# Bias of the linear half of the experts: from a clip with shifted bounds and a GpSimd addition to a bf16 product in PSUM

## What was changed

The linear half's bias plus one is now split into three bf16 parts, as the bias of the second product was, and both are kept as nine rows in the same columns of the weights. After each of the two products of H2, a bf16 product of these rows with a block of ones (three ones rows out of 128) adds b + 1 in PSUM. The clip is then one instruction over 256 columns with constant bounds -6 and 8, and GpSimd only multiplies. At the start there are two more selections on GpSimd and three small bias stores instead of one.

```diff
-        ones3 = sb("ones3", [P, P], BF16)
+        ones = sb("ones", [P, BIASES, P], BF16)
...
-                        sp.dma_start(b2_d.rearrange("c (p j) -> p c j", p=P), b2_parts[:, :, :]).then_inc(bias_out, 16)
-                        sp.wait_ge(bias_out, 16)
+                        for r in range(BIASES):
+                            sp.dma_start(b_d[PARTS * r:PARTS * (r + 1), :].rearrange("c (p j) -> p c j", p=P),
+                                         b_parts[:, :, r, :]).then_inc(bias_out, 16)
+                        sp.wait_ge(bias_out, 16 * BIASES)
...
                         pool.wait_ge(halves_read, 2 * (a + 1))
-                        for c in range(2):
-                            at = slice(P * c, P * (c + 1))
-                            nc.gpsimd.tensor_scalar(lin[:, a % HBUF, at], lin[:, a % HBUF, at],
-                                                    chosen[:, a % WBUF, LIN_B + c:LIN_B + c + 1], None,
-                                                    ALU.add).then_inc(lin_biased, 1)
-                        pool.wait_ge(lin_biased, 2 * (a + 1))
                         nc.gpsimd.tensor_tensor(lin[:, a % HBUF, :], lin[:, a % HBUF, :], glu[:, a % HBUF, :],
                                                 ALU.mult).then_inc(prod_done, 1)
...
-                        for c in range(2):
-                            ins = v.tensor_scalar(lin[:, a % HBUF, P * c:P * (c + 1)], src[:, I + P * c:I + P * (c + 1)],
-                                                  w[:, LIN_LO + c:LIN_LO + c + 1], w[:, LIN_HI + c:LIN_HI + c + 1],
-                                                  ALU.max, ALU.min)
-                        ins.then_inc(halves_read, 1)
+                        v.tensor_scalar(lin[:, a % HBUF, :], src[:, I:2 * I], 1.0 - LIMIT, 1.0 + LIMIT,
+                                        ALU.max, ALU.min).then_inc(halves_read, 1)
...
                         for c in range(2, 4):
-                            ins = nc.tensor.matmul(dst[:, P * c:P * (c + 1)], w[:, P * c:P * (c + 1)], slot[:, a % FBUF, X_AT],
-                                                   start=True, stop=True)
+                            nc.tensor.matmul(dst[:, P * c:P * (c + 1)], w[:, P * c:P * (c + 1)], slot[:, a % FBUF, X_AT],
+                                             start=True, stop=False)
+                            ins = nc.tensor.matmul(dst[:, P * c:P * (c + 1)], w[:, B_AT:B_AT + D // 2].bitcast(BF16),
+                                                   ones[:, c - 1, :], start=False, stop=True)
                         ins.then_inc(ready["H"], 1)
...
-                            ins = nc.tensor.matmul(dst[:, Y_AT], ones3[:, :], w[:, B2_AT:B1_AT].bitcast(BF16), start=False, stop=True)
+                            ins = nc.tensor.matmul(dst[:, Y_AT], ones[:, 0, :], w[:, B_AT:B_AT + D // 2].bitcast(BF16), start=False, stop=True)
```

More of the change, by code:

```diff
@@ L48 @@
 STEPS = UNITS * H // 2
-W1_AT, W2_AT, B2_AT, B1_AT = 0, 2 * I, 2 * I + 2 * D, 2 * I + 2 * D + D // 2
-W_COLS = B1_AT + 8
-GLU_B, LIN_LO, LIN_HI, LIN_B = (B1_AT + 2 * n for n in range(4))
+BIASES, PARTS = 3, 3
+W1_AT, W2_AT, B_AT = 0, 2 * I, 2 * I + 2 * D
+GLU_B = B_AT + D // 2
+W_COLS = GLU_B + 2
 NF = (B * S * 2) // P + E
@@ L203, in atleast, with build @@
         eng.wait_ge(sem, n)
-def build(nc, x_h, wq_h, wv_h, wo_h, cos_h, sin_h, scale_h, gate_w_h, gate_b_h, w1_h, b1_h, w2_h, b2_h, out_h):
+def build(nc, x_h, wq_h, wv_h, wo_h, cos_h, sin_h, scale_h, gate_w_h, gate_b_h, w1_h, b1_h, w2_h, b_h, out_h):
     ctx = ExitStack()
@@ L220, in build @@
         chosen = xall[:, :, :].rearrange("p t d -> p (t d)")[:, 0:WBUF * W_COLS].rearrange("p (n c) -> p n c", n=WBUF)
-        w1, b1 = weights[:, :, W1_AT:W1_AT + 2 * I], weights[:, :, B1_AT:B1_AT + 4]
-        b2 = weights[:, :, B2_AT:B1_AT].bitcast(BF16)
+        w1, glu_b = weights[:, :, W1_AT:W1_AT + 2 * I], weights[:, :, GLU_B:GLU_B + 2]
+        biases = weights[:, :, B_AT:B_AT + D // 2].bitcast(BF16)
         wq, wv, wo = sb("wq", [P, 4 * P]), sb("wv", [P, D]), sb("wo", [P, D])
@@ L253, in build @@
         sq, va = sb("sq", [P, NT]), sb("va", [P, NT])
-        b2_parts, b2_raw = sb("b2_parts", [P, 3, E * D // P], BF16), sb("b2_raw", [P, E * D // P])
+        b_parts, b_raw = sb("b_parts", [P, PARTS, BIASES, E], BF16), sb("b_raw", [P, BIASES, E])
         wts = sb("wts", [P, 2, NT])
@@ L297, in build @@
         m_d = dram("m_d", (2, 3, HALF * S), BF16)
-        b2_d = dram("b2_d", (3, E * D), BF16)
+        b_d = dram("b_d", (BIASES * PARTS, E * D), BF16)
         small_in, big_in = sem("small_in"), sem("big_in")
@@ L324, in build @@
         y_out = [sem(f"y_out{n}") for n in range(FBUF)]
-        slot_copied, halves_read, tanh_done, prod_done, hid_done, lin_biased = (sem(n) for n in (
-            "slot_copied", "halves_read", "tanh_done", "prod_done", "hid_done", "lin_biased"))
+        slot_copied, halves_read, tanh_done, prod_done, hid_done = (sem(n) for n in (
+            "slot_copied", "halves_read", "tanh_done", "prod_done", "hid_done"))
         c_in, s_in, mix_step, mix_tanh, out_done = (sem(n) for n in ("c_in", "s_in", "mix_step", "mix_tanh", "out_done"))
@@ L370, in _ @@
                              (gate_b[:, :], gate_b_h.partition_broadcast(P).rearrange("p a e -> p (a e)")),
-                             (wv[:, :], wv_h), (wo[:, :], wo_h), (b1, b1_h.rearrange("p (e n) -> p e n", e=E)), (b2_raw[:, :], b2_h)):
+                             (wv[:, :], wv_h), (wo[:, :], wo_h), (glu_b, b1_h.rearrange("p (e n) -> p e n", e=E)),
+                             (b_raw[:, :, :], b_h.rearrange("p (r e) -> p r e", r=BIASES))):
                 sp.dma_start(dst, src).then_inc(small_in, 16)
@@ L439, in _ @@
                         sp.wait_ge(weights_made, 1)
-                        sp.dma_start(b2_d.rearrange("c (p j) -> p c j", p=P), b2_parts[:, :, :]).then_inc(bias_out, 16)
-                        sp.wait_ge(bias_out, 16)
+                        for r in range(BIASES):
+                            sp.dma_start(b_d[PARTS * r:PARTS * (r + 1), :].rearrange("c (p j) -> p c j", p=P),
+                                         b_parts[:, :, r, :]).then_inc(bias_out, 16)
+                        sp.wait_ge(bias_out, 16 * BIASES)
                         sp.wait_ge(stacks_made[1], STACK_SETS[1])
-                        sp.dma_start(b2[0:3, :, :], b2_d.rearrange("c (e n) -> c e n", e=E)).then_inc(bias_in, 16)
+                        sp.dma_start(biases[0:PARTS * BIASES, :, :], b_d.rearrange("c (e n) -> c e n", e=E)).then_inc(bias_in, 16)
                     elif name == "xload":
@@ L490, in _ @@
             made(nc.gpsimd.memset(onesb[:, :], 1.0))
-            b = made(nc.gpsimd.memset(ones3[:, :], 0.0))
+            b = made(nc.gpsimd.memset(ones[:, :, :], 1.0))
             pool.wait_ge(consts_made, b)
-            b = made(nc.gpsimd.memset(ones3[0:3, :], 1.0))
+            b = made(nc.gpsimd.affine_select(out=ones[:, :, :], in_=ones[:, :, :], compare_op=ALU.is_ge, fill=0.0,
+                                             base=0, pattern=[[-PARTS, BIASES], [0, P]], channel_multiplier=1))
+            pool.wait_ge(consts_made, b)
+            b = made(nc.gpsimd.affine_select(out=ones[:, :, :], in_=ones[:, :, :], compare_op=ALU.is_ge, fill=0.0,
+                                             base=PARTS - 1, pattern=[[PARTS, BIASES], [0, P]], channel_multiplier=-1))
             pool.wait_ge(consts_made, b)
@@ L529, in _ @@
                         nc.gpsimd.memset(vs[:, :, :, :], 0.0).then_inc(stacks_made[1], 1)
-                        nc.gpsimd.memset(weights[:, :, B2_AT:B1_AT], 0.0).then_inc(stacks_made[1], 1)
+                        nc.gpsimd.memset(weights[:, :, B_AT:B_AT + D // 2], 0.0).then_inc(stacks_made[1], 1)
                         pool.wait_ge(stacks_made[1], 4)
@@ L831, in _ @@
                     elif name == "bias":
[L833 to L842, removed]
+                        v.tensor_scalar(b_raw[:, 0, :], b_raw[:, 0, :], 2.0, None, ALU.mult)
+                        link(v.tensor_scalar(b_raw[:, 1:3, :], b_raw[:, 1:3, :], 1.0, None, ALU.add))
+                        link(v.tensor_copy(b_parts[:, 0, :, :], b_raw[:, :, :]))
+                        link(v.tensor_tensor(b_raw[:, :, :], b_raw[:, :, :], b_parts[:, 0, :, :], ALU.subtract))
+                        link(v.tensor_copy(b_parts[:, 1, :, :], b_raw[:, :, :]))
+                        v.tensor_tensor(b_parts[:, 2, :, :], b_raw[:, :, :], b_parts[:, 1, :, :], ALU.subtract).then_inc(weights_made, 1)
                     elif name == "Q":
@@ L1100 @@
 SMALL_LOADS, STACK_LOADS = 10, 9
-CONSTS, STACK_SETS = 12, (2, 5)
+CONSTS, STACK_SETS = 13, (2, 5)
 R_VAR, R_MS, R_GATE, R_RR, R_CNT, R_TOP = 3, 11, 12, 17, 31, 32
@@ L1138 @@
     w1 = np.asarray(L0_ffn_mlp1_w).reshape(E, D, I, 2).transpose(1, 0, 3, 2).reshape(D, E * 2 * I)
-    b1 = np.asarray(L0_ffn_mlp1_b).reshape(E, 2, P, 2).transpose(2, 0, 3, 1).reshape(P, E * 4)
```

(6 more changed lines are left out.)

## What the kernel has to compute

```python
def _swiglu(h):
    x_glu = jnp.minimum(h[..., ::2], LIMIT)              # LIMIT = 7.0
    x_lin = jnp.clip(h[..., 1::2], -LIMIT, LIMIT)
    return x_glu * jax.nn.sigmoid(ALPHA * x_glu) * (x_lin + 1.0)

def body(acc, ew):                                       # per expert
    w1, b1, w2, b2, we = ew
    h = _swiglu(t @ w1 + b1)                             # 128 -> 512 -> 256
    y = h @ w2 + b2                                      # 256 -> 128
    return (acc + we[:, None] * y, None)
```

## Baseline

| | |
|---|---|
| time, median of 3 | 593.78 us |
| the profiled execution | 590.32 us |
| its span | 588.5 us |
| PE busy | 472.5 us (80%) |
| DVE busy | 481.4 us (82%) |
| POOL busy | 390.0 us (66%) |
| ACT busy | 353.0 us (60%) |
| DVE clip of the linear half, 144 instructions | 52.0 us busy, 404 ns each |
| POOL addition, 144 instructions | 90.7 us busy, 640 ns each |

### One profiled run, no edit

One profiled execution on the slowest core, in us unless ns is written; L12 is line 12 of the kernel. 1 busy time (PEld: TensorE's weight loads), 2 busy tenths in 40 slices (PEclk: granted clock), 3 DMA queues, 4 the chain that ended last, 5 costly groups with the idle time before them and its releaser, 6 DMA issues.

```text
span 588.5 us, 11831 instructions
## 1 busy us (share of the span) xinstructions
PE 472.5 (80%) x3638; PEld 300.8 (51%) x3690; DVE 481.4 (82%) x1775; ACT 353.0 (60%) x679; POOL 390.0 (66%) x511
## 2 busy tenths in 40 slices
PE   0390765977499999989999989989999987877874
PEld 0280211433275666666676666666676654333532
DVE  7938897788587989889897979889897986897563
ACT  0236010564475877686876867686876865555862
POOL 9341387777456967597666867597666867777750
PEclk9985755889799999999999999999999999998997
DMA  9957927316221334206321444206331435454562
GB/s 275 343 196 144 229 90 157 111 52 177 75 74 37 110 92 92 64 25 164 70 74 38 112 85 90 64 26 164 72 72 37 113 90 139 119 163 127 149 172 72
DMA packets 71817, 67.02 MB, mean 114 GB/s; under 512 B 9499, under 2 KB 63387, under 8 KB 69659
## 3 DMA queue, kind: packets, MB, share of 16 engines
q1 hardware_dynamic: 67659, 57.87, 37.4%
q0 software_dynamic: 4096, 8.40, 5.0%
HBM read 37.78 MB, written 28.45 MB: 113 GB/s over the span
## 4 chain that ended last, share of the span: by engine, by line
PE 30%; DVE 28%; POOL 18%; issue 12%; DMA 7%; SPq 2%; ACT 2%; ACTq 0%; DVEq 0%; POOLq 0%
POOL sorted_d L550 11%; DVE bank L795 9%; PE bank L1020 7%; DVE lin L861 4%; PE bank L982 4%; PE bank L1049 4%; PE bank L1092 3%; PE bank L953 3%; PE bank L1080 3%; DVE glu L857 2%; DMA xs<-sorted_d 2%; DVE rowmax L795 2%; DMA xall<-xn_d 2%; PE bank L1070 2%; PE bank L1028 2%
## 5 line engine op out<-in xcount | busy, mean ns | idle before, releaser
L795 DVE CUSTOM_DVE_ANT_0 bank<-bank,mask 128x512 f32<-128x512 f32 (+3 forms) x512 | 240.4, 515 | 41.3 <-PE bank L982 39.8
L600 ACT ACTIVATE probs<-bank 128x512 f32<-128x512 f32 x320 | 188.6, 603 | 96.5 <-PE bank L963 64.1
L982 PE MATMUL bank<-ks,qs 96*128 96x512 bf16 (+3 forms) x512 | 133.1, 323 | 43.6 <-DVE rowmax L795 28.4
L538 POOL TENSOR_SCALAR lin<-lin,xall 128x128 f32<-128x128 f32 x144 | 90.7, 640 | 82.2 <-DVE lin L861 82.2
L953 PE MATMUL bank<-qs,ks 128*128 128x384 bf16 (+3 forms) x460 | 104.3, 297 | 3.6 <-ACT probs L600 2.0
L982 PEld LDWEIGHTS bank<-ks,qs 96*128 96x128 bf16 x512 | 45.7, 102 | 95.9 <-DVE rowmax L795 61.2
L1020 PE MATMUL bank<-probs,vs 128*16 128x512 f32 (+3 forms) x1024 | 84.3, 449 | 2.0 <-ACT probs L600 0.7
L550 POOL DMA_INDIRECT sorted_d<-xall,index x64 | 62.8, 981 | 19.1 <-issue 19.1
L795 DVE DVE_READ_ACCUMULATOR2_ANT rowmax<- 128x1 f32 x512 | 73.0, 143 | 0.0
L661 ACT COPY xall<-weights 128x840 f32 x72 | 64.2, 892 | 7.6 <-DMA sorted_d<-xall,index 6.1
L953 PEld LDWEIGHTS bank<-qs,ks 128*128 128x128 bf16 x512 | 47.7, 99 | 35.0 <-issue 4.7
(11 more groups left out here) (157 smaller groups left out, 718.3 us busy)
## 6 DMA issues: line engine op xcount, KB each, us to landing
parts_d<-parts SPq DMA_DIRECT2D x8, 768.0 KB
ks<-parts_d SPq DMA_DIRECT2D x96, 64.0 KB
sorted_d<-probs SPq DMA_DIRECT2D x4, 1152.0 KB, 8.6
xs<-sorted_d SPq DMA_DIRECT2D x72, 64.0 KB, 2.2
y_d<-slot SPq DMA_DIRECT2D x72, 64.0 KB, 1.5
xall<-in_x SPq DMA_DIRECT2D x16, 256.0 KB, 4.6
xp<-xnT_d SPq DMA_DIRECT2D x14, 256.0 KB, 4.7
qs<-parts_d SPq DMA_DIRECT2D x16, 192.0 KB
```

The costliest lines, as they stand in the source:

```text
L538: nc.gpsimd.tensor_scalar(lin[:, a % HBUF, at], lin[:, a % HBUF, at], chosen[:, a % WBUF, LIN_B + c:LIN_B + c + 1], None, ALU.add).then_in ...
L600: nc.scalar.activation(dst, src, ACT.Exp, scale=float(DH) ** -0.5).then_inc(exp_done, 1)
L795: ins = v.tensor_tensor_reduce(out=scores, in0=scores, in1=mask[:, S - w:S], scale=1.0, scalar=LEAST, op0=ALU.add, op1=ALU.max, accum_out= ...
L982: ins = nc.tensor.matmul(out[:, col:col + w], qs[par][0:MROW, h, P * qt:P * (qt + 1)], ks[par][0:MROW, h, 0:w], start=True, stop=True, ski ...
```

## Forecast, written ahead of the run

TensorE and VectorE together were taken to bound sequences of some 66 us; 0.5 us less each, 2.5 us in five, plus some 1.5 us from the vanished row wait, led to 590.0 us, range 584.5 to 597.0.

## Timing with the edit

The kernel now needs 2.6% more time.

The changed kernel takes 609.42 us (median of 4 runs, 607.26 to 611.57) against 594.37 us of the kernel before: ratio 1.0255, 95% interval 1.0213 to 1.0296. It is slower by 15 us. Its profiled execution took 611.57 us with a span of 609.8; that of before took 590.32 us, less than any of its timed runs, so whole spans of the two differ by more than the medians do. What follows compares stretches.

What follows compares the result with a forecast made beforehand.

Steps and rivals of the forecast that it cites:

- beside the chain: GpSimd, per sequence: loses 19.6 us of work, nearly all off the chain, as it waits 19.4 us for the clips there.
- the 1.2 us wait for a slot's rows: TensorE's wait when GpSimd's backlog delays query and key stores; should vanish in about two sequences, some 1.5 us together.
- The clips: VectorE, per slot: two clips of 0.64 us in the chain become one at 0.37 us, freeing 0.27 us, 4 us per sequence.
- The products: TensorE: two more bf16 products per slot, 0.06 us each in the chain, 1.8 us per sequence, 8.6 us over 72 slots.
- The other side: TensorE's idle time isn't VectorE's doing; 8.6 us of products wholly on the path, less 1.5 us: 601 us; slower 0.21.
- beside the scatter: At the start: the added work and longer bias store lie beside the far longer scatter; no cost was counted.

## Looking back

### Why the prediction was wrong

**The main cause.** The forecast was 590.0 us (584.5 to 597.0), faster with a chance of 0.56; measured 609.42 against 594.37. The loss comes from GpSimd's relief. Without the additions GpSimd reaches its long fp32 subtraction (128x1024, 2.13 us, the last step of cutting the next sequence's queries and keys) earlier, at the moment at which VectorE splits the row maxima. The split's second step, 128x32 elements from two inputs in SBUF, then takes 2.08 us instead of 0.19: it ends when the subtraction ends. This is called the meeting below. TensorE waits for the split, and behind that wait its granted clock falls to 0.50 for about 3 us. With GpSimd's additions left out alone, and nothing else changed, the kernel took 608.6 us; with the subtraction cut into eight short ones, the changed kernel took 597.7 us, although such pieces alone make the kernel before slower, 599.9 us. The other two parts of the change about cancel. The kernel without additions has neither the new clip nor the products, and took 608.6 us; with the new clip (and the added work at the start) it took 598.7 us, and with the products as well, as the changed kernel, 609.4 us.

**The step that failed** is the one that put GpSimd's 19.6 us per sequence "beside the chain" and counted only a gain from it, the 1.2 us wait for a slot's rows. That wait was gone in the changed kernel (0.0 us at the row transposes), but that the relief removed it isn't shown: with the products left out and GpSimd relieved all the same, TensorE waited 0.9 and 1.3 us for a slot's rows in two sequences. And the additions had been a delay: before, GpSimd worked on them from 326.39 to 327.57 us while VectorE split at 326.81, unharmed at 0.19 us, and the subtraction began at 328.33, when the split was over. In the changed kernel the subtraction began at 337.96 and the split's second step at 338.07. The forecast looked at which engine waits for GpSimd, by the semaphores; that two engines hold each other up with no semaphore between them was not in it.

The Trainium skill, "SBUF — State Buffer", section "Who interferes with whom", says that a VectorE instruction with two SBUF inputs contends with a GpSimd instruction that reads SBUF, over a shared pair of ports that it calls an exclusive lock. The 2.08 us beside the subtraction (2.13 us) and the 0.75 us beside the product (0.73 us) agree. The split's second step beside the additions, which also read SBUF, does not: 0.19 us. Here the measurement decides: the GpSimd instructions that held this step up read two whole tiles, and the additions, which did not, read one and a column with the bias. That this is what makes the difference wasn't tested by itself.

**The clips: right.** Forecast was that one 256-wide clip in place of two frees 0.27 us per slot. The instruction took 414 ns against two of 404, and 0.33 to 0.41 us in the chain against 0.64 to 0.72, so about 0.31 us.

**The products: right in size by themselves, too small beside the meeting.** Forecast was 0.06 us each in the chain, 8.6 us over 72 slots at most, and TensorE working 63.5 us of a sequence of 65.5. They stood in the chain with 0.06 us at the full clock and 0.11 us at the lower one. Added alone to the kernel before they made a sequence 1.0 us longer (67.1 against 66.0 us; the whole kernel 599.0 us). With the subtraction in eight pieces the changed kernel's TensorE worked 63.65 of 66.0 us, and a sequence took 65.7 us. So the products about pay for themselves by the clip once the long subtraction is away. That sequence is 0.3 us shorter than before, less than single sequences of the kernel before differ by (65.5 to 66.6 us), so a gain isn't shown. In the changed kernel as it is, the products cost more than forecast: without them it took 598.7 us, some 11 us less, and the clock fell in two of the five sequences with slots instead of in all.

**The other side as forecast was another one.** The forecast had the time end on the slow side, at 601 us, by products wholly on the path. They did cost that much in the changed kernel, but the loss doesn't need them: with only the additions left out, without products, the kernel took 608.6 us, and with the products and the subtraction in pieces 597.7 us.

**The sum.** A sequence went from 66.0 to 68.3 us, 2.3 us longer, and 72 slots fill 4.8 sequences: 11 of the 15 us. In the kernel without the additions a sequence with the split held up but no dip of the clock was 1.7 us longer, and one with a dip 1.4 us longer still; the changed kernel has both in every sequence, and its products, and takes a part back by its clips. The remaining 4 us weren't taken apart. Part seems to lie before the slots: GpSimd issued its last scatter at 158.5 to 160.0 us in the three kernels with the added work at the start (two more selections, a longer bias store), and at 154.5 to 156.9 us in the five without it. The forecast put that work beside the scatter, at nothing; by one execution of each kernel it is some 3 us, and how much of that reaches the end wasn't measured.

### What to carry to other kernels

Before work is taken from an engine that is off the path, look at what it will do in the time that comes free, and beside which instructions of its neighbours: in a tuned order work that looks idle can be what keeps two instructions apart. A VectorE instruction that takes far longer than its like, with a GpSimd instruction that ends at the same moment, is the sign of such a meeting; the chain of waits names the victim, and the timeline of both engines the cause. On a path through TensorE a wait of 2 us can cost more than itself, so read the granted clock behind it: in the changed kernel it was 0.68 and 0.50 in the stretches from 342 to 346 us, behind a step that was held up from 338.07 us.

### What the runs showed of the hardware

- A GpSimd subtraction of two tiles in SBUF held a VectorE instruction of 0.19 us for 2.08 us, to its own end, in each of the five sequences; the same VectorE instruction beside GpSimd's additions, which read one tile and a column with the bias, took 0.19 us. VectorE steps with one input were late too: the split's first step took 0.65 us and ended with GpSimd's product.
- Cut into eight, the two engines took turns: the split's last three steps took 0.34 to 0.37 us each instead of 0.18 to 0.19, about one piece's time (3.10 us for eight is 0.39 us).
- The same wait of TensorE brought the clock down in some sequences and not in others: behind three of five in the kernel without additions, two of five in the one without products, and all five in the changed kernel. What decides wasn't settled, and one dip, in the kernel before with the subtraction in pieces, came behind another wait of TensorE, 1.9 us for a slot's rows.
